# A graph layer on one core: the first x tile alone, short VectorE chains spread out, and eight tiles in a new order

## The diff under test

The first load of x takes tile 0 alone, and tile 1 follows behind W0. Tile 0 is normalised and transposed by itself. VectorE's short dependent steps (the check of the order, the inverse roots, the scale of the weights) become functions that return the number to wait for, and are set between longer instructions. All four engines take the eight tiles in a new order. ScalarE makes tile 6's high part ahead of the first at_hi, and VectorE its last two low parts behind the keys of block 3. The bias of the first row goes from between two builds to behind the aggregates. The first output tile is added and stored in two halves.

```diff
-            sp.dma_start(xn[:, 0:2, :], xv[:, 0:2, :]).then_inc(s_x[0], 16)
+            sp.dma_start(xn[:, 0, :], xv[:, 0, :]).then_inc(s_x[0], 16)
             sp.dma_start(w_sb["W0"][:, 0:2, :], wv[:, 0:2, :]).then_inc(s_w0, 16)
             sp.dma_start(w_sb["W0"][:, 2:4, :], wv[:, 2:4, :]).then_inc(s_w0b, 16)
+            sp.dma_start(xn[:, 1, :], xv[:, 1, :]).then_inc(s_x[1], 16)
...
-            for m in range(MT):
-                sp.wait_ge(s_y, m + 1)
+            for k in range(2):
+                sp.wait_ge(s_y, k + 1)
+                sp.dma_start(ov[:, 0, k * HALF:(k + 1) * HALF], xn[:, 0, k * HALF:(k + 1) * HALF]).then_inc(s_out, 16)
+            for m in range(1, MT):
+                sp.wait_ge(s_y, m + 2)
                 sp.dma_start(ov[:, m, :], xn[:, m, :]).then_inc(s_out, 16)
...
+            def root_guess(k):
+                dve.wait_ge(s_std, k + 1)
+                return mark(v.reciprocal(rstd[:, NORM[k]], std[:, NORM[k]]))
+            def root_square(k, known):
+                t = NORM[k]
+                dve.wait_ge(s_v, known)
+                return mark(v.tensor_tensor(ntn[:, 1, t], rstd[:, t], rstd[:, t], ALU.mult))
...
+            def edge_tiles():
                 dve.wait_ge(s_gsd, 16)
-                link(v.tensor_scalar(s_int, g_src, 7, None, ALU.logical_shift_right))
+                return mark(v.tensor_scalar(s_int, g_src, 7, None, ALU.logical_shift_right))
+            def edge_sources(known):
+                dve.wait_ge(s_v, known)
...
             # VectorE, from the first statistics to the keys
+            statistics(0)
+            dve.wait_ge(s_cnt, 1)
+            copied = mark(v.tensor_copy(cnt[:, :, :], ps_a[:, 0, 0, 0:6].rearrange("p (a b) -> p a b", a=2)))
+            w0_low(0)
...
+            both = statistics(1)
...
+            weight_tops()
...
+            known = aggregates(0, both)
+            dve.wait_ge(s_v, fits)
             v.tensor_tensor(in_order[:, :], chk[:, 7:8], chk[:, 5:6], ALU.mult).then_inc(s_ok, 1)
+            variances(0, known)
...
+            statistics(2)
+            guess = root_guess(0)
             dve.wait_ge(s_okcnt, 1)
...
+            both = statistics(3)
+            dve.wait_ge(s_v, max(first, all_ok))
             v.tensor_tensor(start[:, :], chk[:, 8:9], chk[:, 9:10], ALU.mult).then_inc(s_start, 1)
+            square = root_square(0, guess)
+            known = aggregates(2, both)
+            product = root_product(0, square)
+            means(2, known)
             h0t_low(0)
             w0_low(1)
+            h0t_low(1)
             w0_low(2)
             w0_low(3)
+            factor = root_factor(0, product)
+            top = top_of_all()
+            root_final(0, factor)
+            top = top_guarded(top)
+            power = top_power(top)
+            tiles = edge_tiles()
+            power = unscale(power)
+            edge_sources(tiles)
+            sup_low(0)
+            edge_destinations()
             h0t_low(2)
+            scale(power)
             edge_weights()
+            variances(2, known)
+            edge_weights_low()
...
+            weighted(0, 0)
...
             with dve.If(order_reg == 1):
                 sup_low(5)
+                weighted(1, 1)
                 h0t_low(7)
                 onehot_lo(2, 0, True)
                 weighted(2, 0)
-                sup_low(6)
                 onehot_lo(3, 1, True)
                 weighted(3, 1)
+                sup_low(6)
                 sup_low(7)
...
             # ScalarE
             add_up(0)
-            add_up(1)
-            mean_of(0, 3)
+            mean_of(0, 1, 2)
             normalise(0)
-            normalise(1)
             act.wait_ge(s_w0, 16)
             w0_high(0)
-            h0t_out(0)
             w0_high(1)
-            h0t_out(1)
             act.wait_ge(s_w0b, 16)
             w0_high(2)
+            h0t_out(0)
+            add_up(1)
+            mean_of(1, 1, 4)
+            normalise(1)
+            root(0)
             w0_high(3)
             add_up(4)
+            h0t_out(1)
             add_up(5)
...
             with act.If(order_reg == 1):
+                sup_high(6)
                 at_high(0, 0, False)
-                sup_high(6)
+                sup_high(7)
                 for b in range(2):
                     at_low(b, 0, b)
-                sup_high(7)
...
             # TensorE
             transpose_h0(0)
+            keep_warm(ps_g[:, 1], 6)
+            support_high(0, range(0, 2))
+            pe.wait_ge(s_diag, 1)
+            mm(ps_a[:, 1, 1, 0:P], ones_32[:, :], w_diag[:, :], start=True, stop=True).then_inc(s_wrep, 1)
+            keep_warm(ps_g[:, 1], 4)
+            pe.wait_ge(s_ok, 1)
+            mm(ps_a[:, 0, 1, 0:1], ones_16[:, :], in_order[:, :], start=True, stop=True).then_inc(s_okcnt, 1)
             transpose_h0(1)
-            keep_warm(ps_g[:, 1], 6)
-            for part in (range(0, 2), range(2, FT)):
-                for m in range(2):
-                    support_high(m, part)
+            support_high(0, range(2, FT))
+            support_high(1, range(0, 2))
+            support_high(1, range(2, FT))
             support_low(0)
             transpose_h0(2)
+            support_low(1)
             support_last(0)
-            pe.wait_ge(s_diag, 1)
-            mm(ps_a[:, 1, 1, 0:P], ones_32[:, :], w_diag[:, :], start=True, stop=True).then_inc(s_wrep, 1)
             transpose_h0(3)
-            support_low(1)
             support_last(1)
...
                 build(0)
+                support_last(6)
                 build(1)
-                support_last(6)
                 support(7)
...
                 build(2)
-                pe.wait_ge(s_ones, 2 + FT)
-                first_bias()
                 build(3)
...
-            keep_warm(warm, 6)
+            pe.wait_ge(s_wts, 16 * 8)
+            row_bias(ps_m[:, 1, 0:P], b_sb["b1"][:, :], node_count[:, :])
+            keep_warm(warm, 2)
```

More of the change, by code:

```diff
@@ L69, in gnn_block @@
     SUB = 2
+    HALF = D // 2
     NORM = (slice(0, 2), slice(2, MT))
@@ L192, in gnn_block @@
             "s_dst", "s_wf", "s_sf", "s_w0", "s_w0b", "s_b0", "s_wts", "s_gws", "s_gw3"))
-        s_x = [sem(f"s_x{k}") for k in range(MT // 2)]
+        s_x = [sem(f"s_x{k}") for k in range(MT // 2 + 1)]
         s_const, s_ident, s_ones, s_neg, s_iota, s_bounds = (sem(k) for k in (
@@ L226, in _ @@
             wv = W0.rearrange("(f p) d -> p f d", p=P)
-            sp.dma_start(xn[:, 0:2, :], xv[:, 0:2, :]).then_inc(s_x[0], 16)
+            sp.dma_start(xn[:, 0, :], xv[:, 0, :]).then_inc(s_x[0], 16)
             sp.dma_start(w_sb["W0"][:, 0:2, :], wv[:, 0:2, :]).then_inc(s_w0, 16)
             sp.dma_start(w_sb["W0"][:, 2:4, :], wv[:, 2:4, :]).then_inc(s_w0b, 16)
+            sp.dma_start(xn[:, 1, :], xv[:, 1, :]).then_inc(s_x[1], 16)
             sp.dma_start(w_flat[:, :], edge_weight[0:E].rearrange("(p e) -> p e", p=P)).then_inc(s_wf, 16)
             for m in range(2, MT, 2):
-                sp.dma_start(xn[:, m:m + 2, :], xv[:, m:m + 2, :]).then_inc(s_x[m // 2], 16)
+                sp.dma_start(xn[:, m:m + 2, :], xv[:, m:m + 2, :]).then_inc(s_x[m // 2 + 1], 16)
             sp.dma_start(b0_sb[:, :], b0.rearrange("(a d) -> a d", a=1).broadcast_to([P, D])).then_inc(s_b0, 16)
@@ L247, in _ @@
             ov = out.rearrange("(m p) d -> p m d", p=P)
-            for m in range(MT):
-                sp.wait_ge(s_y, m + 1)
+            for k in range(2):
[3 more added lines that the diff above has]
+                sp.wait_ge(s_y, m + 2)
                 sp.dma_start(ov[:, m, :], xn[:, m, :]).then_inc(s_out, 16)
-            sp.wait_ge(s_out, 16 * MT)
+            sp.wait_ge(s_out, 16 * (MT + 1))
         @block.gpsimd
@@ L296, in mark @@
                 ins.then_inc(s_v, 1)
+                return chain[0]
             def link(ins):
-                mark(ins)
-                dve.wait_ge(s_v, chain[0])
+                dve.wait_ge(s_v, mark(ins))
             def in_pairs(ap):
@@ L316, in _, with x_part, aggregates, variances @@
                                 blk2[:, a].unsqueeze(2).broadcast_to([P, NB, P // 2, 2]), op).then_inc(s_below, 1)
+            def x_part(m):
+                return s_x[m if m < 2 else m // 2 + 1]
             def statistics(m):
[L319 to L329, removed]
+                dve.wait_ge(x_part(m), 16)
+                return mark(v.bn_stats(stats[:, m, :], xn[:, m, :]))
+            def aggregates(m, known):
+                dve.wait_ge(s_v, known)
+                mark(v.bn_aggr(mv[:, m, :], stats[:, m, :]))
+                return mark(v.bn_aggr(mv[:, m + 1, :], stats[:, m + 1, :]))
+            def variances(m, known):
+                dve.wait_ge(s_v, known)
+                v.tensor_scalar(ntn[:, 0, m:m + 2], mv[:, m:m + 2, 1], EPS, None, ALU.add).then_inc(s_var, 1)
+            def means(m, known):
+                dve.wait_ge(s_v, known)
```

(189 more changed lines are left out.)

## What the kernel has to compute

```python
h = relu(layernorm(x))                       # no scale, no shift
s = h @ W0                                   # 512 x 512
h1 = relu(segment_sum(w[:, None] * s[src], dst) + b0)
h2 = segment_sum(w[:, None] * (h1 @ W1)[src], dst) + b1
g = sigmoid(mean over the 1024 nodes of h2)  # one row
z = relu(g @ gW1 + gb1); z = relu(z @ gW2 + gb2); z = relu(z @ gW3 + gb3)
out = x + (z + g @ gWs + gbs)                # the same row added to every node
```

## Where the time went without the edit

| | |
|---|---|
| median of 3 runs | 126.9 us (126.84 to 127.49) |
| profiled execution | 127.02 us, span 125.2 us |
| TensorE busy (PE) | 111.0 us, 89% of the span |
| VectorE busy (DVE) | 100.4 us, 80% |
| ScalarE busy (ACT) | 62.2 us, 50% |
| mean granted TensorE clock | 0.975 of full speed |
| chain that ended last, by engine | PE 71%, DVE 12%, ACT 9%, issue 2%, DMA 2% |

### Its profile

How to read it: one execution, slowest core, us unless ns; L and a number is a source line. 1 busy time by engine, 2 the same in 40 slices (tenths; PEclk the granted TensorE clock), 3 DMA queues, 4 the chain that set the end, 5 groups by cost and what they waited for, 6 DMA issues and landing times.

```text
span 125.2 us, 3468 instructions
## 1 busy us (share of the span) xinstructions
PE 111.0 (89%) x1420; PEld 91.5 (73%) x1420; DVE 100.4 (80%) x189; ACT 62.2 (50%) x223; POOL 7.3 (6%) x30
## 2 busy tenths in 40 slices
PE   3879997999999979999999999999999999998200
PEld 3768876888789868798788878887888888587100
DVE  0998979999999699999999999999980488113690
ACT  4569998979905666184091370731905542200000
POOL 7306500000000000000000000000000000000000
PEclk9999999999999999999999999999999999999955
DMA  3999428998000007100000000000000000000097
GB/s 94 360 395 375 140 52 298 318 400 328 1 5 0 0 5 275 60 5 0 5 0 5 0 3 5 0 0 5 3 5 0 3 0 5 5 0 5 14 380 276
DMA packets 6219, 11.99 MB, mean 96 GB/s; under 512 B 421, under 2 KB 805, under 8 KB 6202
## 3 DMA queue, kind: packets, MB, share of 16 engines
q1 hardware_dynamic: 6010, 11.17, 24.7%
q0 software_dynamic: 192, 0.59, 1.6%
HBM read 9.66 MB, written 2.10 MB: 94 GB/s over the span
## 4 chain that ended last, share of the span: by engine, by line
PE 71%; DVE 12%; ACT 9%; issue 2%; DMA 2%; DVEq 0%; ACTq 0%
PE ps_a L898 15%; PE ps_g L915 13%; PE ps_g L917 12%; PE ps_g L916 12%; PE ps_g L848 9%; DVE xn L621 3%; PE ps_m L1043 2%; ACT sup_hi L700 2%; PE ps_m L842 2%; ACT at_hi L673 2%; DMA dst_flat<-in_dst_dram 2%; DVE oh_lo L397 1%; ACT h0t_hi L645 1%; DVE below L314 1%; ACT w_hi L696 1%
## 5 line engine op out<-in xcount | busy, mean ns | idle before, releaser
L397 DVE TENSOR_TENSOR oh_lo<-iota,pairs 128x3072 f16<-128x3072 f16 x16 | 28.1, 1754 | 0.6 <-PE ps_a L898 0.5
L915 PE MATMUL ps_g<-sup_hi,at_hi 128*128 128x512 f32 x64 | 26.1, 407 | 0.0
L917 PE MATMUL ps_g<-sup_hi,at_lo 128*128 128x512 f32 x64 | 25.0, 391 | 0.0
L916 PE MATMUL ps_g<-sup_lo,at_hi 128*128 128x512 f32 x64 | 24.9, 390 | 0.0
L898 PEld LDWEIGHTS ps_a<-words,oh_lo 128*128 128x128 f16 x768 | 20.7, 96 | 4.6 <-issue 4.5
L898 PE MATMUL ps_a<-words,oh_lo 128*128 128x48 f16 (+1 forms) x768 | 22.2, 184 | 0.8 <-DVE words L442 0.8
L692 ACT ACTIVATE h<-ps_g,w_unscale 128x512 f32<-128x512 f32 x8 | 5.5, 689 | 29.9 <-PE ps_g L917 29.9
L673 ACT ACTIVATE at_hi<-ps_a 128x128 fp32r<-128x128 f32 x64 | 16.6, 289 | 5.0 <-PE ps_a L898 5.0
L442 DVE TENSOR_TENSOR words<-oh_se,w_de 128x1536 f16<-128x1536 f16 x16 | 15.3, 954 | 0.0
L673 ACT ACTIVATION_READ_ACCUMULATOR at_hi<-ps_a 128x1 f32 x64 | 14.2, 222 | 0.0
L917 PEld LDWEIGHTS ps_g<-sup_hi,at_lo 128*128 128x128 f32 x64 | 12.0, 188 | 2.6
(11 more groups left out here) (147 smaller groups left out, 145.6 us busy)
## 6 DMA issues: line engine op xcount, KB each, us to landing
w_gW<-in_L_gnn_gW_dram SPq DMA_DIRECT2D x3, 1024.0 KB, 5.3
xn<-in_x_dram SPq DMA_DIRECT2D x4, 512.0 KB, 7.2
out_dram<-xn SPq DMA_DIRECT2D x8, 256.0 KB, 2.4
w_W<-in_L_gnn_W_dram SPq DMA_DIRECT2D x2, 512.0 KB, 5.4
w_W<-in_L_gnn_W_dram SPq DMA_DIRECT2D x1, 1024.0 KB
w_W<-in_L_gnn_gWs_dram SPq DMA_DIRECT2D x1, 1024.0 KB, 12.6
b_sb<-in_L_gnn_b_dram SPq DMA_DIRECT2D x1, 256.0 KB, 8.5
dst_flat<-in_dst_dram SPq DMA_DIRECT2D x1, 132.0 KB, 2.2
```

Of the source, the lines that this page charges most:

```text
L397: v.tensor_tensor(oh_lo[:, b].rearrange("p c (k two) -> p c k two", two=2), in_pairs(iota_16[:, :]).broadcast_to([P, HC, P // 2, 2]), cols ...
L915: mm(o, at_hi[:, par, s, :], sup_hi[:, s, :], start=False, stop=False, skip_group_check=True)
L916: mm(o, at_hi[:, par, s, :], sup_lo[:, s, :], start=False, stop=False, skip_group_check=True)
L917: last = mm(o, at_lo[:, par, s, :], sup_hi[:, s, :], start=False, stop=s == MT - 1, skip_group_check=True)
```

## Expected

TensorE was taken to bound the kernel from first products to last aggregate, so gains come only from starting its 60.60 us busy stretch earlier: 126.9 - 0.8 (front) - 1.2 (middle) + 0.1 (end) = 125.0 us, range 123.4 to 126.9.

## Timing with the edit

Change in run time: -1.3%.

The changed kernel took 125.06 us (median of 4 runs, 124.63 to 126.12), the kernel before 126.87 us (median of 4): ratio 0.987, 95% interval 0.983 to 0.990. The forecast was 125.0 us.

The account below looks back on a forecast made before the run.

Parts of the forecast that it names:

- The middle: forecast 1.2 us: First build to first aggregate: 0.42 us of filler and 0.81 us waiting for VectorE's words would go, 1.2 us less.
- The front: forecast 0.8 us: Ahead of the first build: one x tile ahead of W0 starts products sooner; 0.8 us expected to arrive at tile 2.
- The step that failed: Front: of the first eight products' 3.31 us, about 1.0 us is waiting for the parts of W0 and h0.
- the 1.9 us that the forecast saw to be won in the front: Front: about 1.0 us waiting for W0 and h0, plus tile 2's 0.87 us wait for tile 0's low part.
- their offset 3 us later: Front: the three gathers' offset, ready at 8.86 us before, would come some 3 us later behind added work.
- the strongest way to a slower kernel: Front: late gathers stall VectorE, TensorE's 0.87 us wait grows to over 3: 128.5 us; slower by over 0.5% given 0.10.
- The end: forecast +0.1 us: End, set by VectorE's eight adds (4.87 us): splitting the first adds an instruction and costs about 0.1 us.

## Looking back

### Why the prediction was right, and the step of it that was wrong

**The main cause.** The kernel became 1.8 us faster (126.87 to 125.06 us) because TensorE came to its first aggregate 1.91 us sooner, at 44.90 in place of 46.81 us; the aggregates, in which it hardly stands, take the same time (60.55 us before, 60.67 after). Some 1.2 us of that come from the middle (from the first build to the first aggregate), 0.7 us from the front (all that lies ahead of the first build). With the middle's new orders alone the kernel took 126.35 us where the kernel before took 127.02, and with the front's alone, the split store with them, 126.34 us: 0.67 and 0.68 us. What is left, some 0.45 us, fits the row bias, which both of these kernels keep between the builds; its move was not timed alone, and in the traces 0.41 us are left for it.

**The middle: forecast 1.2 us, measured 1.20.** The forecast was that TensorE's wait of 0.81 us for VectorE's words came from tile 6's high part, which ScalarE made behind its sixteen-step at_hi, and that the row bias could go. The chain of the kernel before shows that order (start, time, what):

```profile
39.02 2.17 ACT at_hi L673 x16
41.19 0.59 ACT sup_hi L650
```

From the first build to the first aggregate TensorE took 10.48 us before and 9.28 after. The new orders alone brought it to 9.69 us and took the wait away; the other 0.41 us are put down to the bias, which takes 0.35 us between the builds with the new orders alone. With the front moved and the old orders kept, the wait was still 0.80 us, and the chain ran through at_hi, tile 6's high part, its low part, the keys and the words to the build. Which of the new orders was needed for it was not taken apart: ScalarE makes the high part sooner, and VectorE makes tile 6's low part only behind the words, and either might have done.

**The bias behind the aggregates costs nothing.** From the last aggregate's end to the product with the last h1 TensorE takes 0.94 us before and after (107.36 to 108.30, 105.57 to 106.51): the bias stands where four fillers stood, in the wait for ScalarE's h1.

**The front: forecast 0.8 us, measured 0.71, but one step was wrong.** The step that failed: the forecast read the first eight products, 3.31 us, as about 1.0 us of waiting for parts of W0 and h0. TensorE was not waiting. Its busy time before, in two stretches there (stretch, length, busy us of PE, PEld, DVE, ACT, POOL, granted clock, DMA):

```profile
9.60:10.80 1.20, 1.20 (x10) 1.09 (x9) 0.83 (x2) 1.20 (x3) 1.04 (x1) 1.00 1.06 401
10.80:12.00 1.20, 1.20 (x3) 0.92 (x4) 1.17 (x4) 1.20 (x4) 0.90 (x2) 1.00 1.07 375
```

TensorE is busy for 1.20 of 1.20 us in both. Its products were slow: counted from the start of the first, two ended after 1.19 us and five after 2.47 us, 0.43 us apart; the seventh and the eighth ended after 3.07 and 3.31 us, 0.24 us apart, and later ones start 0.23 us apart. That is first the lower of its two levels, 1.2 and 2.4 GHz, and then the upper; the eight transposes ahead of them (1.94 us, where four later ones take 0.60) ran at the lower too. Nor did the parts come late: tile 1's high part was done at 10.94 us and the last high part of W0 at 11.97 us, each over a microsecond ahead of the end of the first product that waits for it (the third at 12.21, the fifth at 13.06 us), where one product at this pace takes 0.76 us by itself. The Trainium skill, "TensorE: Matmul & The Clock Gate", section "Wait — 56ns, not 53.3ns?", gives 426.7 ns between products of 512 columns at the lower level and 215.7 ns at the upper; the rows here come near both with 0.43 and 0.23 us.

So the 1.9 us that the forecast saw to be won in the front were a wait of 0.87 us, which went, and slow products, which the orders did not touch. After, the same products still ran at the lower level: 1.22 us for the first two, which began behind an idle spell of 1.61 us.

The place was off as well. The forecast had its 0.8 us arrive at tile 2, whose products start 0.81 us sooner in the profile after (18.73 for 19.54 us). That so much arrived there is chance: in the four profiles of the new front they start between 18.73 and 19.62 us, the last with the front alone and 0.08 us later than before, though its first products came 1.24 us sooner (9.35 for 10.59 us). Six transposes of the edges now stand ahead of tile 2. What the front gives shows at the first build, where TensorE has done the same work: 0.58 us with the front alone, 0.71 in the whole change. With the front alone TensorE stood nowhere between its first products and the first build (35.75 us), where before it stood 0.87 and 0.16 us. So it is in part luck that the size came out near: half of what the forecast saw there was no wait to be won.

**The gathers.** The forecast had their offset 3 us later, and it is (11.86 for 8.86 us); it named that as the strongest way to a slower kernel, through a wait grown to over 3 us. The wait came to 0.77 us of VectorE, and 0.53 us of TensorE behind it, in one profile, where the gather took 5.1 us to land, and to nothing in three others of the new front, where it took 3.2 to 3.6 us. The 128.5 us that the forecast gave this way do not follow from its own terms either: with the wait at 3 us in place of 0.87 they give 129.0 us, or 127.9 with the middle's gain and the end's cost.

**The end: forecast +0.1 us.** The adds take 4.93 us (115.47 to 120.40) in place of 4.87. Behind the aggregates the profile after has 0.09 us more, but the kernels of the experiments lie between 17.83 and 18.1 us there, with and without the split store. So the split shows no gain; a cost this small is not told apart from the scatter.

**Not forecast: 0.12 us given back in the aggregates.** TensorE stood 0.24 us ahead of the sixth build (52.53 us). The profile calls the wait "issue"; VectorE's words for that build had ended at 52.43 us, 0.10 us ahead of it. The wait comes with the middle's new orders: it is 0.27 us with these alone, and there is none with the front alone. It did not grow when TensorE came sooner: in a run with more fillers in the front the first aggregate began at 44.31 us, 0.59 us sooner than in the profile after, and the wait was 0.25 us, as VectorE's words came sooner too.

### What to carry to other kernels

Look for the place where the bounding engine waits last before its long unbroken stretch, and follow the chain back: if an in-order engine puts a long job (here sixteen steps, 2.17 us) ahead of a short one that the chain needs, turn the two round, or take the wait for the short one out of the chain. Work that stands between two waits is free only while the waits last; once they go, move it to the next wait. And before a slow stretch of TensorE is called a wait, compare the time of one product with that of the same product later on.

### What the runs showed of the hardware that was not expected

The granted clock of a stretch can read 1.00 while TensorE runs at half speed. Before, the stretch from 8.2 to 19.5 us reads 1.00, and its first five products end 0.43 us apart, where later ones take 0.23; after, the stretch reads 0.85, because the transposes at 6.22 us ran at full speed (0.64 us for four) and the clock then fell behind the idle 1.61 us (it reads 0.50 from 8.7 to 12.0 us). The higher mean clock of the kernel before (0.975 against 0.963) therefore does not say that its front ran faster. And the same front differs from one execution to the next: the four transposes of tile 0 took 0.64 us in two profiles of the new front and 1.09 us in two others, with the same work ahead of them, so one profile of this stretch is not enough to price half a microsecond in it.
